# Selective scan: GpSimd's in-place products moved one column off, ScalarE's state copies moved two steps later

**Profile.** How to read it: one execution, slowest core, us unless ns; L and a number is a source line. 1 busy time by engine, 2 the same in 40 slices (tenths; PEclk the granted TensorE clock), 3 DMA queues, 4 the chain that set the end, 5 groups by cost and what they waited for, 6 DMA issues and landing times. The chain is left out here.

```text
span 11909.3 us, 143202 instructions
## 1 busy us (share of the span) xinstructions
PE 9340.3 (78%) x34584; PEld 3293.3 (28%) x34584; DVE 10623.1 (89%) x6847; ACT 8559.4 (72%) x13829; POOL 9183.8 (77%) x3956
## 2 busy tenths in 40 slices
PE   8877777777777777777777777777777777588888
PEld 2322222222222222222222222222222222133333
DVE  6769999999999999999999999999999999856665
ACT  6767777777777777777777777777777777455555
POOL 0019999999999989999999999999999999521210
PEclk9988888888888888888888888888888888799898
DMA  3347777777777777777777777777777777644341
GB/s 106 116 132 181 182 182 172 181 182 184 176 180 187 183 170 180 187 183 171 181 187 182 170 182 186 182 172 182 180 182 177 186 181 181 146 108 99 92 105 48
DMA packets 577589, 1948.34 MB, mean 164 GB/s; under 512 B 106614, under 2 KB 111638, under 8 KB 562198
## 3 DMA queue, kind: packets, MB, share of 16 engines
q1 hardware_dynamic: 573714, 1938.65, 68.0%
q10 hardware_dynamic: 3076, 0.97, 0.1%
HBM read 1532.38 MB, written 406.85 MB: 163 GB/s over the span
## 5 line engine op out<-in xcount | busy, mean ns | idle before, releaser
L1052 POOL TENSOR_TENSOR dBu<-rep,shared 128x1024 f32<-128x1024 f32 x2304 | 5369.4, 2358 | 872.8 <-DMA rep<-dd_dram 863.0
L846 ACT ACTIVATE pd<-rep,a_now 128x1024 f32<-128x1024 f32 x2304 | 2560.9, 1112 | 376.8 <-DVE hC L1021 181.3
L776 PE MATMUL py<-hC,fold 128*32 128x512 f32 x6144 | 2128.7, 830 | 806.1 <-POOL h L1063 624.5
L1012 DVE TENSOR_TENSOR_SCAN pd<-pd,carry,dBu 128x1024 f32<-128x1024 f32 x1152 | 2699.2, 2343 | 32.2 <-ACT pd L846 30.5
L1063 POOL TENSOR_TENSOR shared<-shared 128x1024 f32<-128x1024 f32 x768 | 1805.7, 2361 | 368.8 <-ACT carry L854 313.0
L1021 DVE TENSOR_TENSOR hC<-pd,shared 128x1024 f32<-128x1024 f32 x1536 | 1880.7, 1224 | 174.9 <-DMA shared<-bc_dram 44.2
L1063 POOL TENSOR_TENSOR h<-h,shared 128x1024 f32<-128x1024 f32 x768 | 1801.8, 2354 | 149.6 <-ACT carry L854 135.5
L887 ACT ACTIVATE shared<-shared,turned_b 128x192 f32<-128x192 f32 x4096 | 1529.1, 442 | 15.5 <-ACT shared L874 5.4
L776 PE MATMUL py<-h,fold 128*32 128x512 f32 x3072 | 1268.9, 712 | 186.1 <-POOL h L1063 119.1
L776 PE MATMUL py<-shared,fold 128*32 128x512 f32 x3072 | 1385.3, 758 | 0.0
L756 PE MATMUL pd<-eye,shared 128*128 128x128 f32 x6144 | 881.4, 289 | 505.0 <-DVE h L1012 210.1
(11 more groups left out here) (180 smaller groups left out, 15307.0 us busy)
## 6 DMA issues: line engine op xcount, KB each, us to landing
rep<-dd_dram SPq DMA_DIRECT2D x1024, 768.0 KB, 12.2
shared<-bc_dram SPq DMA_DIRECT2D x3584, 128.0 KB, 4.7
u<-u_dram SPq DMA_DIRECT2D x128, 768.0 KB, 6.7
dd_dram<-LG SPq DMA_DIRECT2D x256, 384.0 KB, 4.5
dd_dram<-RL SPq DMA_DIRECT2D x256, 384.0 KB, 3.4
y_dram<-y SPq DMA_DIRECT2D x256, 384.0 KB, 7.1
shared<-y_dram SPq DMA_DIRECT2D x63, 1536.0 KB, 15.9
u_dram<-shared SPq DMA_DIRECT2D x32, 1536.0 KB, 7.6
```

The lines of the kernel that those rows point to most:

```text
L776: last = mm(py[32 * g:32 * g + 32, t2(t)], fold[:, :], weighted(3 * j + g)[:, t2(t)], start=(j % 4 == 0), stop=(j % 4 == 3), skip_group_ch ...
L846: go(dst, rep[:, half, 0, g, :], ACT.Exp, scale=a_now[:, column(i)]).then_inc(S.exped, 1)
L1012: v.tensor_tensor_scan(turned(state(i), k), turned(decay, k), turned(drive, k), first, ALU.mult, ALU.add).then_inc(S.scanned, 1)
L1052: nc.gpsimd.tensor_tensor(dBu[:, ring(c, p), :], rep[:, half, 1, g, :], BB[:, r, :], ALU.mult).then_inc(S.dbu, 1)
```

**Starting point.**

| what | value |
|---|---|
| median of 3 runs | 11923.14 us (11898.55 to 11937.39) |
| profiled execution, its own time | 11911.13 us |
| its span | 11909.3 us |
| busy share of the span: VectorE, GpSimd, TensorE, ScalarE | 89%, 77%, 78%, 72% |
| one undisturbed chunk (5142.3 to 5214.4 us, 72.10 us long): VectorE busy, GpSimd busy, ScalarE busy | 71.04, 69.60, 56.94 us |
| the chunk before it (77.70 us long): VectorE busy, GpSimd busy | 71.37, 70.29 us |
| in that chunk, ScalarE's idle time before L921 at 5115.78 us, ended by TensorE's L776 | 2.87 us |
| in 2000 to 9000 us: idle of VectorE's L1012 forms that ACT L854 ended | 52.9 us in 23 waits |

**Reference program.**

```python
def step(hst, inp):
    u_i, dt_i, b_i, c_i = inp
    dA = jnp.exp(dt_i[..., None] * A)
    hst = dA * hst + (dt_i * u_i)[..., None] * b_i[:, :, None, :]
    y = jnp.einsum('bkdn,bkn->bkd', hst, c_i)
    return (hst, y)
...
y = _local_reverse(ys[:, 0], ...) + _local_reverse(ys[:, 1], ...) \
  + _local_reverse(ys[:, 2, :, ::-1], ...) + _local_reverse(ys[:, 3, :, ::-1], ...)
```

**Change tried.** The six kept buffers get 1,025 columns. Forward directions keep the state in columns 1 to 1024 and write the product to columns 0 to 1023; backward directions mirror this and GpSimd goes over the columns backwards. So the last state stays in its column, GpSimd no longer waits for ScalarE's copy, and that copy is issued two tiles later. What next writes a kept buffer waits for the copy. The two sets of buffers swap places in SBUF, one `reduce_states` of TensorE moves ahead of one `turn_back`, and small steps of ScalarE move by one tile.

```diff
-        hC = sb("hC", [128, 6, T])
+        h = sb("h", [128, 6, T + 1])
+        hC_own = sb("hC", [128, 3, T])
...
+        LATER = 2
...
+        def kept(i, k):
+            return h[:, KEPT.index(i) % 6, 1:T + 1] if k < 2 else h[:, KEPT.index(i) % 6, 0:T]
+        def kept_last(i, k):
+            return h[:, KEPT.index(i) % 6, T:T + 1] if k < 2 else h[:, KEPT.index(i) % 6, 0:1]
+        def weighted(i, k):
+            if is_kept(i):
+                return h[:, KEPT.index(i) % 6, 0:T] if k < 2 else h[:, KEPT.index(i) % 6, 1:T + 1]
...
+        def saved_before(bk, c, i):
+            before = KEPT.index(i) - 6
+            if before >= 0 and c < NC - 1:
+                return [carries(bk, c, KEPT[before])]
+            return [carries(bk, c - 1, KEPT[before])] if before < 0 and c > 0 else []
...
+        SAVED_AT = [min(q + LATER, NS - 1) if q in KEPT else q for q in range(NS)]
...
@@ tensor body
                 turn_back(bk, c, 10)
+                reduce_states(n, k, 2)
                 turn_back(bk, c, 11)
-                reduce_states(n, 2)
                 turn_back(bk, c, 12)
...
@@ scalar: expo, for tiles 9 to 14
                     act.wait_ge(S.reduced, done(kept_reduced(n, i)))
-                    dst = kept(i)
+                    for count in saved_before(bk, c, i):
+                        act.wait_ge(S.carried, done(count))
+                    dst = kept(i, k)
...
-                     5: [(log, 0)],
-                     8: [(copy_delta, 0)],
+                     4: [(log, 0)],
+                     9: [(copy_delta, 0)],
...
-                     17: [(log, 1)],
+                     16: [(log, 1)],
...
-            SCALE = {0: 2, 2: 2, 3: 2, 4: 2, 5: 6, 6: 5}
-            SCALE_NEXT = {20: 4, 21: 3, 23: 6}
+            SCALE = {0: 3, 2: 1, 3: 2, 4: 4, 5: 3, 6: 6}
+            SCALE_NEXT = {20: 4, 21: 4, 23: 5}
...
                     if c < NC - 1:
-                        save_state(bk, k, c, i)
+                        for q in range(NS):
+                            if SAVED_AT[q] == i:
+                                save_state(bk, k, c, q)
...
@@ gpsimd: weigh
-                if c < NC - 1:
-                    pool.wait_ge(S.carried, done(carries(bk, c, i)))
-                nc.gpsimd.tensor_tensor(kept(i), kept(i), CC[:, r, :], ALU.mult).then_inc(S.hc_pool, 1)
+                nc.gpsimd.tensor_tensor(turned(weighted(i, k), k), turned(kept(i, k), k), turned(CC[:, r, :], k),
+                                        ALU.mult).then_inc(S.hc_pool, 1)
```

More of the change, by code:

```diff
@@ L405, in phase_scan @@
         CC = a.shared[:, 9 * T:13 * T].rearrange("p (r t) -> p r t", r=4)
-        h_shared = a.shared[:, 13 * T:16 * T].rearrange("p (i t) -> p i t", i=3)
+        hC_shared = a.shared[:, 13 * T:16 * T].rearrange("p (i t) -> p i t", i=3)
         turned_b = sb("turned_b", [128, 2, TB, J])
         dBu = sb("dBu", [128, 4, T])
-        h_own = sb("h", [128, 3, T])
-        hC = sb("hC", [128, 6, T])
+        h = sb("h", [128, 6, T + 1])
+        hC_own = sb("hC", [128, 3, T])
         carry = sb("carry", [128, NS])
@@ L444, in is_kept, with state @@
             return i in KEPT
[L446 to L457, removed]
+        def kept(i, k):
[5 more added lines that the diff above has]
+                return h[:, KEPT.index(i) % 6, 0:T] if k < 2 else h[:, KEPT.index(i) % 6, 1:T + 1]
+            slot = place(i) // 3 % 3 * 2 + i % 3
+            return hC_own[:, slot, :] if slot < 3 else hC_shared[:, slot - 3, :]
+        def state(i, k):
+            return kept(i, k) if is_kept(i) else pd[:, i % 2, :]
+        def saved_before(bk, c, i):
[3 more added lines that the diff above has]
+            return [carries(bk, c - 1, KEPT[before])] if before < 0 and c > 0 else []
         def kept_reduced(n, i):
@@ L508, in ring @@
             return (c * DRIVEN + p) % 4
+        SAVES = tuple(q for i in range(NS) for q in range(NS)
+                      if (q == i and q not in KEPT) or (q in KEPT and min(q + LATER, NS - 1) == i))
+        SAVED_AT = [min(q + LATER, NS - 1) if q in KEPT else q for q in range(NS)]
         def carries(bk, c, i):
-            return (bk * (NC - 1) + c) * NS + i + 1
+            return (bk * (NC - 1) + c) * NS + SAVES.index(i) + 1
         def scale_order(step):
@@ L766, in skip, with reduce_states @@
                 last.then_inc(S.skipped, 1)
-            def reduce_states(n, j):
+            def reduce_states(n, k, j):
                 if j % 4 == 0:
@@ L775, in reduce_states @@
                     for g in range(3):
-                        last = mm(py[32 * g:32 * g + 32, t2(t)], fold[:, :], weighted(3 * j + g)[:, t2(t)],
+                        last = mm(py[32 * g:32 * g + 32, t2(t)], fold[:, :], weighted(3 * j + g, k)[:, t2(t)],
                                   start=(j % 4 == 0), stop=(j % 4 == 3), skip_group_check=True)
@@ L793, in body @@
                 n, s = bk * NC + c, c % 2
-                reduce_states(n, 0)
+                reduce_states(n, k, 0)
                 if left:
                     add_up(n + 1, 0)
-                reduce_states(n, 1)
+                reduce_states(n, k, 1)
                 turn_back(bk, c, 9)
                 turn_back(bk, c, 10)
+                reduce_states(n, k, 2)
                 turn_back(bk, c, 11)
-                reduce_states(n, 2)
                 turn_back(bk, c, 12)
@@ L809, in body @@
                 skip(n, s, 0)
-                reduce_states(n, 3)
-                reduce_states(n, 4)
+                reduce_states(n, k, 3)
+                reduce_states(n, k, 4)
                 if left:
@@ L814, in body @@
                 skip(n, s, 1)
-                reduce_states(n, 5)
+                reduce_states(n, k, 5)
                 if left:
                     turn_du(n + 1, 1)
-                reduce_states(n, 6)
+                reduce_states(n, k, 6)
                 if left >= 2:
@@ L822, in body @@
                     make_step(n + 2, 0)
-                reduce_states(n, 7)
+                reduce_states(n, k, 7)
             chunk_loop(pe, body)
@@ L833, in pick_a, with expo @@
                 act.wait_ge(S.a_picked, done(bk + 1))
-            def expo(bk, c, i):
+            def expo(bk, k, c, i):
                 half, r, g = where(i)
@@ L853, in save_state @@
                     act.wait_ge(S.hc_dve, done(weighed_dve(n, i)))
-                go(carry[:, i:i + 1], state(i)[:, last_of(k)], ACT.Identity).then_inc(S.carried, 1)
+                go(carry[:, i:i + 1], kept_last(i, k) if is_kept(i) else pd[:, i % 2, last_of(k)], ACT.Identity).then_inc(S.carried, 1)
                 if not is_kept(i):
@@ L933, in _ @@
             for i in range(2):
-                expo(0, 0, i)
+                expo(0, 0, 0, i)
             copy_x_dbl(1)
@@ L957, in body @@
                     if c < NC - 1:
-                        save_state(bk, k, c, i)
+                        for q in range(NS):
+                            if SAVED_AT[q] == i:
+                                save_state(bk, k, c, q)
                     if i + 2 < NS:
-                        expo(bk, c, i + 2)
+                        expo(bk, k, c, i + 2)
                     elif left:
@@ L963, in body @@
                             pick_a(bk + 1, (k + 1) % K)
-                        expo(*((bk, c + 1) if c < NC - 1 else (bk + 1, 0)), i + 2 - NS)
+                        expo(*((bk, k, c + 1) if c < NC - 1 else (bk + 1, (k + 1) % K, 0)), i + 2 - NS)
                     if i == 2 and (c > 0 or k > 0):
@@ L1001, in scan @@
                     dve.wait_ge(S.dbu_turned, done(n * TURNED + i - 8))
-                    decay, drive = kept(i), pd[:, i % 2, :]
+                    decay, drive = kept(i, k), pd[:, i % 2, :]
                 else:
@@ L1007, in scan @@
                         dve.wait_ge(S.reduced, done(kept_reduced(n, i)))
+                        for count in saved_before(bk, c, i):
+                            dve.wait_ge(S.carried, done(count))
                 first = 0.0
@@ L1011, in scan @@
                     first = carry[:, i:i + 1]
-                v.tensor_tensor_scan(turned(state(i), k), turned(decay, k), turned(drive, k),
+                v.tensor_tensor_scan(turned(state(i, k), k), turned(decay, k), turned(drive, k),
                                      first, ALU.mult, ALU.add).then_inc(S.scanned, 1)
@@ L1020, in weigh @@
                 dve.wait_ge(S.reduced, done(weighted_reduced(n, i)))
-                v.tensor_tensor(weighted(i), pd[:, i % 2, :], CC[:, r, :], ALU.mult).then_inc(S.hc_dve, 1)
+                v.tensor_tensor(weighted(i, 0), pd[:, i % 2, :], CC[:, r, :], ALU.mult).then_inc(S.hc_dve, 1)
             v.memset(W1[HALF:HALF + 1, :], 1.0).then_inc(S.w2_cast, 1)
@@ L1053, in drive, with weigh @@
                                         ALU.mult).then_inc(S.dbu, 1)
-            def weigh(bk, c, i):
+            def weigh(n, k, i):
                 half, r, g = where(i)
-                n = bk * NC + c
```

(4 more changed lines are left out.)

**After the run.** The edit hardly moved the run time (-0.36%).

The changed kernel takes 11872.1 us (median of 6 runs, 11863.93 to 11876.77), against 11917.03 us for the kernel before (median of 6 runs). The ratio is 0.9964, with an interval of 0.9951 to 0.9977: about 45 us faster.

The account below looks back on a forecast made before the run. The prediction took VectorE to set the time, with only its waits to be won: 11923 us, less 70 for waits for ScalarE, plus 30 for TensorE's new order, gives 11883 us, range 11750 to 12060 us.

Parts of the forecast that it names:

- VectorE sets the time, and only its waits can be won: Undisturbed chunk of the table: VectorE busy 71.04 of 72.10 us, its work left alone by the change.
- GpSimd is not what VectorE waits for: GpSimd's wait for ScalarE's copies, 313.0 us in one buffer set, is removed, but VectorE does not wait for GpSimd.
- The part in which ScalarE stood for a scan goes, some 70 us of VectorE's 106 us of waits for ScalarE: ScalarE standing for a scan before the next decay: about two thirds of 106 us goes, some 70 us.
- The large waits follow a chain that the change does not shorten: VectorE's large single waits, up to 3.6 us, follow a ScalarE step that stood 2.87 us for TensorE's sums; they stay.
- TensorE's new order costs 30 us, as GpSimd's earlier product hides most of it: Transpose of tile 11 behind the sums, 1.3 us late; GpSimd's product about a microsecond earlier; 30 us left as loss.
- The way to a slower kernel: Transpose late in every chunk: 1.3 us times 128 chunks, 166 us against 70, so 12020 us; slower overall: 0.28.
- GpSimd may go backwards more slowly: GpSimd's backward products slower than 2361 ns: a tenth more is 181 us, mostly taken by slack; slower overall: 0.28.

**Why the prediction came out right, and on which wrong step.**

**The main cause.** The kernel is faster because GpSimd's products no longer wait for ScalarE's copies of the last states. With the shifted buffers, and TensorE's and ScalarE's lists and the copies as before, taking that wait out brought the time from 11878.8 to 11813.0 us, 66 us; with the new orders of these lists the same step was worth 145 us (12114.1 to 11969.5 us). The shifted buffers alone, with the wait in place, gave a ratio of 0.9976 (0.9966 to 0.9986), 11878.8 against 11914.0 us; their products are shorter, but the two sets of buffers also swapped places, and the runs do not separate the two. Together these are 101 us; the late copies and the new orders gave back 59 us, which leaves the measured 45 us (the pieces come from different sets of runs and do not close to the microsecond).

**"VectorE sets the time, and only its waits can be won."** Right for the fastest kernel, the one with the shifted buffers and without GpSimd's wait, but with the old orders and copies at once: its scan phase took 9368.8 us against 9464.6 us before, and VectorE's waits ahead of scans in it 139.0 us against 219.5 us. In the profiled executions of the kernels before and after no wait was won. The waits ahead of scans were 219.5 and 218.3 us; the phase took 13.1 us less (9464.6 to 9451.5 us), of which 12 us are VectorE's busy time (9062 to 9050 us), and 24.7 us less lay behind the phase, in code that the change does not touch. So the whole gain of 45 us is shown by timed runs, and not placed by these traces.

**"GpSimd is not what VectorE waits for."** This step failed. It was read from the releasers of VectorE's waits, where GpSimd hardly appears (4.8 us). Taking GpSimd's wait out was worth 66 us, and 145 us under the new orders. A releaser is only the last link. GpSimd's product is needed by TensorE's sums, TensorE works its list in order, and the transposes that feed VectorE, and ScalarE's output copy with the decays behind it, stand after such sums. With the wait put back under the new orders, VectorE's waits for transposes rose from 21.5 to 212.5 us, which shows this path. The profile of the kernel before had a sign of it. ScalarE's copies held GpSimd's products up for 313.0 us in one buffer set, and TensorE stood 624.5 us for GpSimd's products on its costliest line:

```profile
L776 PE MATMUL py<-hC,fold 128*32 128x512 f32 x6144 | 2128.7, 830 | 806.1 <-POOL h L1063 624.5
```

**"The part in which ScalarE stood for a scan goes, some 70 us of VectorE's 106 us of waits for ScalarE."** The size fits the 67 us by which the kernel with late copies and without the new orders (11845.4 us) beat the kernel before, the cause does not. ScalarE's idle time ahead of its copies that scans ended did go, from 531.5 to 0.9 us, but its idle time ahead of the decays rose from 376.8 to 767.1 us: the next decay needs the same scan. VectorE's waits of the two kinds that make up the 106 us (for ScalarE's copies, and for decays ahead of scans into PSUM) read 109 us afterwards. With old orders and no GpSimd wait, moving the copies later changed 11813.0 to 11845.4 us, no gain. Under the new orders the late copies are worth 97 us (11969.5 to 11872.1 us), but that repairs what those orders cost.

**"The large waits follow a chain that the change does not shorten."** Half right. They are still there (120.8 us ahead of tile 17 in the changed kernel, 92.4 us before). With the shifted buffers and the wait out, all else old, they were 70.5 us. They come with a thing that the forecast left out, the clock granted to TensorE. The example that it used, ScalarE standing 2.87 us for TensorE's sums at 5115.78 us, lies just behind a stretch at 1.2 GHz (5104.09 to 5114.33 us). TensorE's work ahead of those sums, in that chunk and in the undisturbed one after it (start us, us):

```profile
5105.86 3.72 PE L724 MATMUL pp<-xdbl,w_dt 38*96 38x512 f32 x4
5109.51 3.73 PE L764 MATMUL py<-u,w_skip 96*96 96x512 f32 x4
```

```profile
5181.90 1.95 PE L724 MATMUL pp<-xdbl,w_dt 38*96 38x512 f32 x4
5183.78 1.96 PE L764 MATMUL py<-u,w_skip 96*96 96x512 f32 x4
```

The same eight matmuls take 3.5 us longer. In the kernel before, all of VectorE's 149.1 us of waits ahead of tiles 10 to 17 fall in the 67 chunks of 128 in which TensorE ran at 1.2 GHz for a part of the stretch from tile 9 to tile 17; in the other 61 chunks there are none. Without GpSimd's wait it is 91.9 us in 52 chunks, and none in 76. In the timed runs, too, the mean granted clock goes with the time: 0.858 to 0.862 before, 0.875 to 0.877 in the changed kernel, 0.875 to 0.879 in the fastest (11813.0 us), 0.841 to 0.844 in the slowest (12260.0 us). How much of the gain comes through the clock, and how much of the clock only follows from an engine that stands less, the runs do not separate.

**"TensorE's new order costs 30 us, as GpSimd's earlier product hides most of it."** Right in mechanism, and near in size: together with ScalarE's new steps it seems to cost 27 us in the changed kernel, and 16.4 us of idle time are seen ahead of tile 11, where there were none. What hides it was shown by putting the new orders into the kernel before, where the product is late: 12260.0 us, 348 us slower, with 358.0 us of waits for transposes. That is 2.8 us a chunk. The way to a slower kernel had been priced at 1.3 us a chunk, from sums at TensorE's full clock (1.84 us, at a granted clock of 1.00). Where TensorE stood 2.90 us for the late product, its clock fell, and the same sums took 3.24 us at a granted clock of 0.56.

**"GpSimd may go backwards more slowly."** It does not: in the two backward directions the products of each tile took 1.92 to 2.37 us in the mean, in the forward ones 2.00 to 2.37 us.

**A term at nothing.** The forecast gave the shifted buffers by themselves no term; they were worth about 29 us by the ratio (35 us by the medians).

So the time was met by luck in its larger part: a gain of the right size was put down to ScalarE that was GpSimd's and the buffers', beside a loss rightly put down to the orders. What stays open: how GpSimd's earlier product cuts VectorE's waits under the old orders, and what part the clock has in it; which of the moves within the new orders costs the waits ahead of tiles 16 and 17, why late copies seem to cost time under the old ones, and how much of the 24.7 us behind the scan phase is more than chance.

**What to carry to other kernels.**

An engine that hardly appears as the releaser of the bottleneck's waits can still set them, through an in-order engine between: follow the releasers two links back, and ask what stands in that list behind the wait. Moving an operation later does not win its wait if the next one on the same engine needs the same event; look at which idle line grows when one shrinks. Where a wait stands in some chunks only, compare a chunk with it and one without, and look at TensorE's granted clock in both: here the same eight matmuls took 7.4 and 3.8 us. And when a change bundles a freed dependency with a reordering, take them apart: here the freed dependency with the buffers that it needs was worth 101 us, and the bundle 45 us.

**What the runs showed of the hardware.**

GpSimd's product of 128 x 1024 values took 2.35 to 2.38 us in the mean for every tile before. With buffers of 1,025 columns it takes 1.92 to 2.00 us in three of the six buffers (the second, third and sixth) and 2.34 to 2.37 us in the other three, in all runs with the shifted buffers, forwards and backwards, and in the one that put the wait back too. In GpSimd's timeline of the changed kernel the two kinds stand side by side, the drives (L1077) at 2.35 us as ever:

```profile
5069.87 2.36 POOL L1077 TENSOR_TENSOR dBu<-rep,shared 128x1024 f32<-128x1024 f32 x1
5072.30 1.93 POOL L1085 TENSOR_TENSOR h<-h,shared 128x1024 f32<-128x1024 f32 x1
...
5115.07 2.36 POOL L1085 TENSOR_TENSOR h<-h,shared 128x1024 f32<-128x1024 f32 x1
```

Counted from the start of the tensor, the short ones are those in which neither the state nor the product begins at a multiple of 16 bytes (a buffer is 4,100 bytes long, so the six begin 0, 4, 8, 12, 0 and 4 bytes past one, and the other operand 4 bytes on). That fits all six buffers and was not tested by itself; where the buffers lie in SBUF changed as well. The Trainium skill, in "GPSIMD Engine Reference", section 2.1, calls about 2.5 cycles an element the floor for two inputs; with the clock of 1.2 GHz in its section 1 that is an estimate of 2.13 us for 1,024 elements. The trace's 1.93 us lies below it, and the measurement decides.
